# A recurrence of 256 steps on one core: the score's fold moved to ScalarE, its products by v made fp32, and the order of TensorE's products around them

### Which function is being tuned?

```python
attn = softmax(f @ g^T); x = gamma * (attn @ h) @ Wv + bv + x        # layer 0, per batch
t = tokens(x)
# layer 1: a scan over the 256 tokens, all 8 batches together, window of 5
temp    = tanh(H_prev @ W1 + (ht @ W2) + H_prev_tilde @ W3)          # (8, 5, 128)
w_t     = softmax(temp @ v, axis=1)
ht_hat  = sum(H_prev_tilde * w_t, axis=1)
ht_tilde = ht + relu(ht_hat)                                         # the step's result
t = t + scan(layernorm(t))
t = t + moe(layernorm(t))    # 8 experts, top 2, gelu(x @ W1 + b1) @ W2 + b2
```

### What was edited?

- ACT takes the tanh of psA once, in fp32 (`Tf`). DVE's subtraction is gone, and so are the fp16 parts of v.
- v by the tanh, and minus v by the last tanh, are one fp32 product each (which PE carries out as two passes, as it does with the fold) instead of three fp16 products each. Minus v stands between C's and R's products; the six h products stand behind R's.
- The linear part of GF is an `ACT.Relu` on ACT directly behind `th`, on all 128 partitions; the nodes are then written over partitions 0 to 63 (before: 64 to 127). DVE's L1014 is gone.
- PE multiplies zeros by zeros to stay busy (before: v by zeros); at the end of attention 16 such products of 512 columns are put ahead of the last transposition and 14 behind it, and three ahead of the first step. The tile of zeros is twice as wide.

```diff
             def tanh_of_item(p):
-                act.activation(Tp[0][p][:, :], psA[p][:, 0:W5], ACT.Tanh, scale=1 / WS).then_inc(t1_ready, 1)
                 act.activation(Tf[p][:, :], psA[p][:, 0:W5], ACT.Tanh, scale=1 / WS).then_inc(tf_ready, 1)
...
                         act.activation(th[p][:, 0:W4, 1], psS[p][:, 0:W4], ACT.Tanh, bias=-K0 / 2, scale=0.5 / WS
                                        ).then_inc(th_ready, 1)
+                        act.activation(GF[p][:, 0:W4 - B], psS[p][:, B:W4], ACT.Relu, bias=K0 * WS, scale=-1.0
+                                       ).then_inc(g_ready, 1)
...
                         act.wait_ge(z_ready, n + 1)
-                        act.activation(GF[p][NODE0:P, :], Z[p][NODE0:P, :], ACT.Tanh, bias=half_nodes, scale=half_nodes).then_inc(f_ready, 1)
+                        act.wait_ge(g_ready, n + 1)
+                        act.activation(GF[p][0:NODES, :], Z[p][0:NODES, :], ACT.Tanh, bias=half_nodes, scale=half_nodes).then_inc(f_ready, 1)
...
+            def keep_busy(out, cols, times, alone=False):
+
+                for _ in range(times):
+                    pe.matmul(out[:, 512 - cols:512], idle[:, 0:P], idle[:, 0:cols], start=alone, stop=alone)
...
+                    if i == B + 3:
+                        keep_busy(bank[2], 512, 16, True)
                     transpose_h(i - 4)
+                    if i == B + 3:
+                        keep_busy(bank[2], 512, 14, True)
...
                         product(in5(psA[p][:, 0:W5]), w3w, relu, False, False, ALL_PRODUCTS[:2])
-
-                    if chain:
-
-                        if first:
-
-                            pe.wait_ge(tf_ready, 1)
-                        product(psA[q][:, 0:W5], w2w, h_parts(k, i + 1, WIN), True, False)
-                        product(in5(psA[q][:, 0:W5]), w13w, [bc(h) for h in h_parts(k, i, 1)],
-                                False, False)
-                    if chain and not first:
+                        pe.matmul(psS[p][:, 0:W4], nv32[:, :], Tf[1 - p][:, B:W5], start=True, stop=False)
 
                         pe.wait_ge(r2_ready, n)
                         product(in5(psA[p][:, 0:W5]), w3w, relu, False, True, ALL_PRODUCTS[2:]).then_inc(projected, 1)
-
-                        if k == 0 and i == 1:
-
-                            pe.wait_ge(t2_ready, 1)
-                        product(psS[p][:, 0:W4], nvw, [Tp[j][1 - p][:, B:W5] for j in range(2)], True, False)
-
-                        spin(psS[p], 1)
+                        h_products(k, i, q)
+                        keep_busy(psS[p], 256, 1)
+
                         pe.wait_ge(g_ready, n)
                         pe.wait_ge(f_ready, n)
                         pe.matmul(psS[p][:, 0:W4], fold_w, GF[1 - p][:, :], start=False, stop=False)
-
-                        tanh4 = [Tp[j][p][:, 0:W4] for j in range(2)]
-                        pe.wait_ge(t1_ready, n + 1)
-                        product(psS[p][:, 0:W4], vw, tanh4, False, False, PRODUCTS[:2])
-                        pe.wait_ge(t2_ready, n + 1)
-                        product(psS[p][:, 0:W4], vw, tanh4, False, True, PRODUCTS[2:]).then_inc(score_ready, 1)
-                        if not unit:
-
-                            spin(psA[q], 4)
+                        pe.wait_ge(tf_ready, n + 1)
+                        pe.matmul(psS[p][:, 0:W4], v32[:, :], Tf[p][:, 0:W4], start=False, stop=True).then_inc(score_ready, 1)
...
-                        dve.wait_ge(tf_ready, n + 1)
-                        dve.tensor_tensor(Tp[1][p][:, :], Tf[p][:, :], Tp[0][p][:, :], ALU.subtract
-                                          ).then_inc(t2_ready, 1)
...
-                        dve.tensor_scalar(GF[p][0:NODE0, 0:W4 - B], psS[p][0:NODE0, B:W4], -K0 * WS, 0.0, ALU.add, ALU.min
-                                          ).then_inc(g_ready, 1)
```

More of the change, by code:

```diff
@@ L118, in build @@
         vrep = sb("vrep", [P, P])
-        idle = sb("idle", [P, IDLE], F16)
+        idle = sb("idle", [P, 512], F16)
         def parts(name, n):
             return [sb(f"{name}_{i}", [P, n], F16) for i in range(2)]
-        w2p, w3p, w13p, vp, nvp, wrp = (parts(n, P if n != "wrp" else E) for n in ("w2p", "w3p", "w13p", "vp", "nvp", "wrp"))
+        w2p, w3p, w13p, wrp = (parts(n, P if n != "wrp" else E) for n in ("w2p", "w3p", "w13p", "wrp"))
+        v32 = sb("v32", [P, P])
+        nv32 = sb("nv32", [P, P])
         f1p = parts("f1p", E * HID)
@@ L167, in build @@
         Tf = pair("Tf", [P, W5])
-        Tp = [pair(f"Tp{i}_", [P, W5], F16) for i in range(2)]
         th = pair("th", [P, W5, 2])
@@ L634, in _, with h_products @@
             product(psA[1][:, 0:W5], w2w, h_parts(0, 0, WIN), True, True).then_inc(projected, 1)
-            def spin(out, times):
-                for _ in range(times):
-                    pe.matmul(out[:, 512 - IDLE:512], vp[0][:, :], idle[:, :], start=False, stop=False)
+            def h_products(k, i, q):
+                product(psA[q][:, 0:W5], w2w, h_parts(k, i + 1, WIN), True, False)
+                product(in5(psA[q][:, 0:W5]), w13w, [bc(h) for h in h_parts(k, i, 1)], False, False)
             def early_work(i, par, jb):
@@ L697, in tile @@
                         pe.matmul(psS[p][:, 0:W4], fold_w, GF[1 - p][:, :], start=False, stop=False)
-                        tanh4 = [Tp[j][p][:, 0:W4] for j in range(2)]
-                        pe.wait_ge(t1_ready, n + 1)
-                        product(psS[p][:, 0:W4], vw, tanh4, False, False, PRODUCTS[:2])
-                        pe.wait_ge(t2_ready, n + 1)
-                        product(psS[p][:, 0:W4], vw, tanh4, False, True, PRODUCTS[2:]).then_inc(score_ready, 1)
-                        if not unit:
-                            spin(psA[q], 4)
+                        pe.wait_ge(tf_ready, n + 1)
+                        pe.matmul(psS[p][:, 0:W4], v32[:, :], Tf[p][:, 0:W4], start=False, stop=True).then_inc(score_ready, 1)
+                    if first:
+                        keep_busy(bank[2], 512, 3, True)
+                        pe.wait_ge(tf_ready, 1)
+                        h_products(k, i, q)
+                    if chain and not first and not unit:
+                        keep_busy(psA[q], 256, 4)
                     _, before, _ = (experts_step(k, base, i - 1, k > TILES) if i else
@@ L767, in split_weights @@
                 done = 0
-                for whole, to in ((w2, w2p), (w3, w3p), (w13, w13p), (vrep, vp)):
+                for whole, to in ((w2, w2p), (w3, w3p), (w13, w13p)):
                     done = split2(whole[:, :], to, done)
                 dve.wait_ge(split, done)
-                for i in range(2):
-                    dve.tensor_scalar(nvp[i][:, :], vp[i][:, :], -1.0, None, ALU.mult).then_inc(split, 1)
+                for to, scale in ((v32, WS), (nv32, -WS)):
+                    dve.tensor_scalar(to[:, :], vrep[:, :], scale, None, ALU.mult).then_inc(split, 1)
                 return done + 2
@@ L968, in tile @@
                     early, _, expert = experts_step(k, base, i, k > TILES)
-                    if chain and not (k == 0 and i == 0):
-                        dve.wait_ge(tf_ready, n + 1)
-                        dve.tensor_tensor(Tp[1][p][:, :], Tf[p][:, :], Tp[0][p][:, :], ALU.subtract
-                                          ).then_inc(t2_ready, 1)
-                        if not (k == 0 and i == 1):
-                            halves(p, q, 1, 0.5).then_inc(e_ready, 1)
+                    if chain and k * TS + i > 1:
+                        halves(p, q, 1, 0.5).then_inc(e_ready, 1)
                     def other():
```

31 lines of the change are left out of this document (13 added, 18 removed).

### What does the profiler show before the change?

The page is one execution under the profiler, slowest core; times in us unless marked ns, Lnnn a source line. Parts: engine busy times, 40 slices in busy tenths (PEclk is TensorE's granted clock), DMA queues, the critical chain, the costliest instruction groups (busy, mean ns, idle before and its releaser), DMA issues. The chain is left out here.

```text
span 599.3 us, 20654 instructions
## 1 busy us (share of the span) xinstructions
PE 542.2 (90%) x6808; PEld 394.3 (66%) x6808; DVE 472.0 (79%) x3380; ACT 378.3 (63%) x1441; POOL 47.7 (8%) x101
## 2 busy tenths in 40 slices
PE   6987659999999999999999999999999999999987
PEld 4554236667767777777777777776677677776766
DVE  2476558888888888888888888888888888888873
ACT  3255556666666666767676666666666666666654
POOL 1010000100000000000000101010101010100010
PEclk9587659999999999999999998899999999999999
DMA  8000000000000000000000000000000000000000
GB/s 232 5 2 0 0 2 3 2 3 2 8 2 3 7 3 8 2 7 3 7 3 6 3 7 2 8 2 7 3 6 3 7 3 7 2 7 3 7 2 10
DMA packets 7512, 5.90 MB, mean 10 GB/s; under 512 B 1216, under 2 KB 6896, under 8 KB 7408
## 3 DMA queue, kind: packets, MB, share of 16 engines
q1 hardware_dynamic: 6784, 4.57, 2.7%
q10 hardware_dynamic: 528, 0.03, 0.1%
q0 software_dynamic: 96, 0.00, 0.0%
HBM read 3.55 MB, written 1.05 MB: 8 GB/s over the span
## 5 line engine op out<-in xcount | busy, mean ns | idle before, releaser
L472 ACT ACTIVATE th<-bank 128x32 f32<-128x32 f32 x255 | 51.2, 201 | 132.8 <-PE bank L623 132.8
L948 DVE SCALAR_TENSOR_TENSOR DE<-CC,yh 128x40 f32<-128x40 f32 x509 | 101.6, 200 | 26.6
L623 PE MATMUL bank<-Tp,vp 128*128 128x32 f16 x765 | 100.7, 183 | 20.0 <-DVE Tp L972 7.9
L731 PE MATMUL bank<-f,hid 128*128 128x128 f32 x512 | 114.1, 305 | 1.0 <-ACT hid L492 0.6
L944 DVE TENSOR_TENSOR_SCAN CC<-th,DE 128x16 f32<-128x16 f32 x510 | 113.0, 221 | 0.5
L496 ACT ACTIVATE GF<-Z,cst 64x32 f32<-64x32 f32 x255 | 103.7, 407 | 12.1 <-DVE Z L1000 3.5
L697 PEld LDWEIGHTS bank<-GF,cst 128*128 128x128 f32 x510 | 76.9, 190 | 41.6 <-issue 40.5
L492 ACT ACTIVATE hid<-bank,b1T 128x128 f32<-128x128 f32 x256 | 94.0, 368 | 13.4 <-PE bank L623 5.5
L623 PEld LDWEIGHTS bank<-Tp,vp 128*128 128x128 f16 x765 | 69.5, 114 | 46.7 <-DVE Tp L972 23.9
L697 PE MATMUL bank<-GF,cst 128*128 128x32 f32 x510 | 96.4, 271 | 3.1 <-ACT GF L496 2.5
L623 PE MATMUL bank<-xnT,f1p 128*128 128x128 f16 x1024 | 98.9, 219 | 0.2 <-ACT hid L492 0.2
(11 more groups left out here) (139 smaller groups left out, 891.7 us busy)
## 6 DMA issues: line engine op xcount, KB each, us to landing
x_tok<-in_x_dram SPq DMA_DIRECT2D x4, 256.0 KB, 4.7
f<-in_L_ffn_W_dram SPq DMA_DIRECT2D x1, 1024.0 KB
out_dram<-acc SPq DMA_DIRECT2D x16, 64.0 KB
w<-in_L_attn_W_dram SPq DMA_DIRECT2D x3, 64.0 KB, 3.9
cst<-shape_constants_dram SPq DMA_DIRECT2D x1, 148.5 KB, 2.4
wfg<-in_L_conv_Wf_dram ACTq DMA_DIRECT2D x1, 8.0 KB, 2.2
wfg<-in_L_conv_Wg_dram ACTq DMA_DIRECT2D x1, 8.0 KB, 2.5
bhc<-in_L_conv_bh_dram POOLq DMA_DIRECT2D x1, 0.1 KB, 3.7
```

The costliest lines, as they stand in the source:

```text
L472: act.activation(th[p][:, 0:W4, 1], psS[p][:, 0:W4], ACT.Tanh, bias=-K0 / 2, scale=0.5 / WS).then_inc(th_ready, 1)
L623: mm = pe.matmul(out, weight[i], data[j], start=(start and n == 0), stop=(stop and n == len(which) - 1))
L731: mm = pe.matmul(psO[e % 2][:, 0:D], hid[u % 2][:, :], f2[:, u, :], start=(half == 0), stop=(half == HH - 1))
L948: return dve.scalar_tensor_tensor(DE[to][:, :, side].rearrange("p (w b) -> p w b", b=B), CC[frm][:, B:W5 + B, 1].rearrange("p (w b) -> p w ...
```

### How long did it take before?

| | |
|---|---|
| median of 3 runs | 601.0 us (600.69 to 608.08) |
| profiled execution | 601.18 us, its span 599.3 us |
| PE busy | 542.2 us (90%) |
| DVE busy | 472.0 us (79%) |
| ACT busy | 378.3 us (63%) |
| mean granted TensorE clock | 0.951 |
| first tanh of the scores to the last one | 85.42 to 577.98 us |

### Did it help?

Faster: a run takes 4.6% less time than it did.

The changed kernel takes 579.05 us in the median of four runs (572.54 to 582.32), the kernel before 604.54 us beside it (600.69 to 608.10). Runs of either kernel differ by up to 10 us with the clock that the core was granted, so the ratio is taken of the undisturbed ones: 0.954, with a 95% interval of 0.948 to 0.960. The change makes the kernel faster by 4 to 5%. The profiled execution is the one of 582.32 us, with a span of 580.4 us; its mean granted clock is 0.941, that of the quickest run 0.967, since attention ran at half clock in it almost throughout.

What follows compares the result with a forecast made beforehand. One chain through the engines back to `th` bounds each step, 1.88 us when quiet. From 601.2 us, less 17.8 (quiet steps) and 5 (disturbed steps), plus 1.2 (zeros): 579.6, predicted 580 us; range 564 to 592, with the middle rival to 610.

Steps and rivals of the forecast that it cites:

- v as one fp32 pair: PE behind the fold: v's pair starts at +1.39, `th` comes at +1.81; quiet step 1.88 to 1.81, -17.8 us.
- h and minus v at no cost: PE: minus v's pair is covered by R's wait for DVE, h behind R just hidden ahead of the fold; no cost.
- Relu at no cost: ACT behind `th`: Relu overlaps `th` and lies in the gelu's wait for its products; 0 taken, bounds 0 and 0.21 us a step.
- the two copies: ACT copies, to fp16 in tile 0 and in step 1, which could overlap but do not; said to speak for the slower rival.
- slower rival: ACT becomes the bound: Relu waits for `th`'s end, the gelu for Relu's; step 2.02 us, 628 us in all; chance 0.19.
- Disturbed steps: Steps slower than a quiet one: 10 us left instead of 15, as DVE has two instructions less; -5 us.
- step 1's copy: ACT in each tile's step 1: the copy behind Relu makes the gelu 0.26 late, 15 times, 3.9 us.
- Step 13: In each tile's step 13 PE is late by 0.22, 15 times: 3.3 us that stay.
- Zeros at attention's end: PE: sixteen zero products delay the last transposition by 0 to 3.5 us, 1.6 taken, 0.4 given back; +1.2 us.
- what would make it all wrong: A clock granted at 0.50 within the scan for more than a few microseconds, since PE has fewer products.
- The first `th`: Sign at the scan's start: a first `th` later than 87 us would say the zeros cost more than taken.

Runs made afterwards that it cites:

- gf_before: Changed kernel with GF made as before: nodes on partitions 64 to 127, linear half on VectorE, no Relu; median 579.2 us.
- h_ahead: Changed kernel with TensorE's order as before: h's six products between C and R, minus v's pair behind R; median 576.5 us.
- nodes_high: Changed kernel with the nodes on partitions 64 to 127 again, nothing else moved; median 590.4 us.
- v_fp16: Changed kernel with v and minus v as three fp16 products each, the fp16 tanh and VectorE's subtraction back; median 587.5 us.
- relu_dve: Changed kernel with GF's linear half on VectorE, partitions 64 to 127, nodes still on 0 to 63, no Relu; 718.05 to 772.74 us.
- no_zeros: Changed kernel without the products with zeros at attention's end (16, 14 and three); four runs: 585.17, 594.12, 801.49 and 801.80 us.
- zeros_behind: Changed kernel without the 16 products with zeros ahead of the last transposition, the 14 and three kept; median 579.1 us.
- one_wait: Changed kernel with one wait less on TensorE, the fold waiting for the nodes alone; median 561.1 us, 0.934 of the kernel before.
- before_swap: Kernel before with the fold's two waits on TensorE in the other order, the nodes' first; median 606.5 us, ratio 0.993.

### Why was the prediction right, and where not?

**v as one fp32 pair: right, in mechanism and nearly in size.** The fold at +1.18, v's pair 0.21 behind it and `th` 0.04 behind v's end came as worked out; the step is 1.820, where I had 1.81. From 1.875, which I rounded up to 1.88, that is 14.0 us, not 17.8. gf_before shows that this term makes the step short without the move of GF.

**h and minus v at no cost: right.** h_ahead has the same step with the old order.

**Relu at no cost: the right value for an incomplete reason.** I chose the Identity over the two copies for its likeness to Relu. nodes_high shows that likeness isn't what counts: with the nodes on 64 to 127 the same Relu holds the gelu up, and the step costs 0.068 us more. The change moved the nodes to partition 0, and in the sum I gave that no term. The slower rival's other wait, Relu behind `th`'s end, occurs in none of the kernels. I also wrote that moving Relu gains nothing by itself and that all the gain has to come from the tanh, the subtraction and v. v_fp16 refutes that: with all three as before, its scan is 15.9 us shorter, 9 of them by the step of 1.840. Once v is a pair, the move is worth only the 1.9 us between gf_before and the changed kernel.

**Disturbed steps: sign right, size wrong.** I had 10 us left of 15; 5.2 are left of 16.3. The 3.9 us for step 1's copy did not come, for the same reason: the gelu no longer waits for the copy's end (gf_before, with the nodes on 64 to 127, still has 2.5 there). Step 13 costs 3.3 us, as predicted. Of the 11.1 us gained, gf_before has 7.5 without the move of GF, and v_fp16 6.9 with that move and the subtraction kept. Either does most of it, so the 11.1 can't be given to one of them.

**Zeros at attention's end: price right, role wrong.** The last transposition came 1.0 us late in the profile of the changed kernel (1.9 to 2.5 in others), and 0.5 us came back behind it: +0.5 to +1.9, and the scan's first two steps, 2.02 us each before, give back about 0.3 more; I had +1.2 (with 1.6 for the middle of 0 to 3.5, which is 1.75). But I treated the clock as something that the scan keeps anyway. Without the zeros two runs in four take 801 us. I named that danger (fewer products for PE) as what would make it all wrong, and gave it no chance; that the fewer products are the reason, no run shows.

**The first `th`: a bad sign.** I wrote that a first `th` later than 87 us would mean dear zeros. It came at 91.63, after an attention at half clock. t1's last transposition stands at 71.3 to 73.8 us in five of the later kernels (nodes_high, gf_before, relu_dve, no_zeros, zeros_behind), in whose profiles the clock rises to 1.00 for part of attention, and at 79.6 to 80.7 in three (one_wait, v_fp16, h_ahead), where it stays at 0.50 as in the changed kernel; attention's code is the same in all. That spread, not the change, is the 5.7 us; what decides it is not shown.

So the scan gave 25.1 us where I had 22.8, and that sum is near by luck in part: the step gave 3.8 less than I had and the disturbed steps 6.1 more. Attention took 5.7 that belong to no term, and 580 came close to the median of 579 partly because it offset the scan's surplus: the two quicker runs, 572.5 and 576.6, are below the forecast.

### What carries over to other kernels?

When an instruction moves to another partition, look at its neighbours on the engine, not only at its own duration: here one start partition decided about overlaps worth 15 us, and on the wrong engine it cost far more. Before undoing or dropping work that looks idle, read which clock the next stage starts with: a stage that runs at full clock may not be able to get there by itself. And when one wait has been taken off a path, read the new chain anew: the second wait ahead of the fold was worth nothing before the change and 14 us of the scan after it.

### What did the runs show of the hardware?

**Start partitions and overlap.** ScalarE: with the nodes on 64 to 127 the nodes and `Tf` behind them start 0.024 to 0.026 us after the end of their predecessor; so do, in the same kernel, `ul` behind `Tf`, the copy to fp16 behind Relu, and the gelu behind Relu or behind the copy. With the nodes on 0 to 63 all those that don't wait for another engine overlap by 0.013 to 0.126 us. Not all pairs change: `th` to Relu overlaps by 0.107 in either. And the gelu overlaps the Identity of step 8 even with the nodes on 64 to 127 (ACT of nodes_high):

```profile
309.79 0.18 ACT L473 ACTIVATE GF<-bank 128x24 f32<-128x24 f32 x1
309.86 0.21 ACT L484 ACTIVATE rl<-ul 128x8 f32<-128x8 f32 x1
309.96 0.37 ACT L493 ACTIVATE hid<-bank,b1T 128x128 f32<-128x128 f32 x1
```

One rule fits every one of these pairs: an instruction waits for the end of the one before it if it reads SBUF from another start than the last instruction that read SBUF, or writes SBUF at another start than the last that wrote. `th` and Relu have PSUM as input and plain numbers as constants, so the nodes are the last to have read SBUF when the gelu comes, whose bias lies at partition 0; the Identity, where there is one, has read SBUF from partition 0 in between. The Trainium skill (VectorE: DVE Perf Modes, Two Vector instructions with no wait between them) gives such a rule, for SBUF and PSUM each and by groups of 32 partitions, as a model for VectorE. The VectorE rows agree (0.032 us behind the end on 64 to 127, 0.082 ahead of it on 0 to 63), and the ScalarE rows fit it as well; other start partitions than 0 and 64 were not tried.

**A second wait on TensorE.** The trace has the wait for the nodes in a semaphore instruction of its own, 0.051 us long, ahead of the fold's weights, which start 0.113 us behind the nodes' end; with one wait they start 0.051 behind it. It is the wait written last that is set apart, since swapping the two in before_swap had the same effect, and there the instruction of its own waits for the linear half. The Trainium skill (Perfetto Trace Analysis, Identifying Dependency Chains) says that an instruction that waits for several engines may get such semaphore instructions ahead of it; the rows agree, and give the price.

**Two states of the clock.** The same scan stayed at 1.00 for 467 us behind the zeros and, in the profile of no_zeros, at 0.50 for 693 us without them, with PE busy for 461 us of the one and for all but 0.1 of 638 us of the other. In relu_dve it fell at about 190 us, after tiles in which VectorE had often kept PE waiting, and did not come back up to the end of the scan.
